# Three engine programs without their loops over batches, a fourth bank for the up products, and silu from tanh

**Profile.** How to read it: one execution, slowest core, us unless ns; L and a number is a source line. 1 busy time by engine, 2 the same in 40 slices (tenths; PEclk the granted TensorE clock), 3 DMA queues, 4 the chain that set the end, 5 groups by cost and what they waited for, 6 DMA issues and landing times. The chain is left out here.

```text
span 1416.7 us, 25732 instructions
## 1 busy us (share of the span) xinstructions
PE 1306.6 (92%) x8860; PEld 601.1 (42%) x8860; DVE 520.5 (37%) x1629; ACT 1125.7 (79%) x1306; POOL 177.3 (13%) x286
## 2 busy tenths in 40 slices
PE   7689999999998999999999899999977799889996
PEld 4322333332332333333233233333326687777775
DVE  4402013213232322322232133221326677777776
ACT  4569999999998999999899999999973344444442
POOL 0000010011001001100100100010011232233223
PEclk9989999999999999999999999999998899999998
DMA  6415203112310401131040213101100000000000
GB/s 206 148 32 168 61 27 114 36 36 72 105 34 28 123 27 59 49 105 35 28 123 28 61 46 105 34 27 38 31 0 1 8 16 8 15 15 15 7 15 23
DMA packets 38807, 74.68 MB, mean 53 GB/s; under 512 B 4000, under 2 KB 23328, under 8 KB 38688
## 3 DMA queue, kind: packets, MB, share of 16 engines
q1 hardware_dynamic: 37536, 68.90, 16.2%
q10 hardware_dynamic: 1152, 4.19, 0.8%
HBM read 39.53 MB, written 33.55 MB: 52 GB/s over the span
## 5 line engine op out<-in xcount | busy, mean ns | idle before, releaser
L864 ACT ACTIVATE p_sb<-psum 128x1024 f32<-128x1024 f32 x1024 | 942.9, 1080 | 36.6 <-PE psum L774 34.5
L790 PE MATMUL psum<-p_sb,v_w 128*32 128x512 f32 x4096 | 553.2, 612 | 0.7 <-ACT p_sb L864 0.7
L774 PE MATMUL psum<-q_sb,k_sb 32*128 32x512 f32 x2048 | 374.3, 500 | 25.8 <-ACT p_sb L864 22.1
L774 PEld LDWEIGHTS psum<-q_sb,k_sb 32*128 32x128 f32 x2048 | 162.2, 183 | 406.4 <-ACT p_sb L864 381.9
L1095 ACT ACTIVATE act_h<-psum 128x512 f32<-128x512 f32 x128 | 75.7, 598 | 131.5 <-PE psum L1019 131.3
L894 DVE COPY o_sb<-psum 128x512 f32<-128x512 f32 x64 | 44.3, 692 | 361.3 <-PE psum L790 361.3
L1119 DVE SCALAR_TENSOR_TENSOR acc<-psum,comb,acc 128x128 f32<-128x128 f32 x512 | 144.1, 345 | 34.5 <-PE psum L1042 25.9
L1042 PEld LDWEIGHTS psum<-e,act_h 128*128 128x128 f32 x1024 | 134.9, 194 | 11.9 <-issue 2.6
L1042 PE MATMUL psum<-e,act_h 128*128 128x128 f32 x1024 | 137.7, 278 | 0.0
L790 PEld LDWEIGHTS psum<-p_sb,v_w 128*32 128x32 f32 x4096 | 81.1, 108 | 128.5 <-issue 125.7
L1019 PE MATMUL psum<-xh,w_hi 128*128 128x512 f32 x192 | 94.9, 494 | 36.9 <-DVE silu L1142 29.2
(11 more groups left out here) (102 smaller groups left out, 835.1 us busy)
## 6 DMA issues: line engine op xcount, KB each, us to landing
q_sb<-q_rows SPq DMA_DIRECT2D x32, 512.0 KB, 3.9
q_rows<-parts SPq DMA_DIRECT2D x24, 512.0 KB, 4.9
k_rows<-parts SPq DMA_DIRECT2D x24, 512.0 KB, 5.1
k_sb<-k_rows SPq DMA_DIRECT2D x128, 96.0 KB
x_sb<-in_xT ACTq DMA_DIRECT2D x8, 512.0 KB, 4.8
q_rows<-bound SPq DMA_DIRECT2D x8, 512.0 KB, 4.2
x_t<-in_x SPq DMA_DIRECT2D x16, 256.0 KB, 3.7
result<-o_t SPq DMA_DIRECT2D x16, 256.0 KB, 2.3
```

Of the source, the lines that this page charges most:

```text
L774: mm = pe.matmul(psum[:, 2 * slot(p) + hh], k_sb[rows, u, t * P:(t + 1) * P].bitcast(F32R), q_sb[rows, u, c * NC:(c + 1) * NC].bitcast(F32 ...
L790: mm = pe.matmul(psum[32 * j:32 * j + 32, 6 + o % 2], v_w[:, u, t, j, :], p_sb[:, s % EXP_SLOTS, j, :], start=(t == 0), stop=(t == NT - 1))
L864: act.activation(p_sb[:, s % EXP_SLOTS, 2 * pair:2 * pair + 2, :], psum[:, 2 * slot(p):2 * slot(p) + 2, :], ACT.Exp).then_inc(exps, 1)
```

**Starting point.**

- time, median of 3: 1421.29 us (1420.65 to 1421.34)
- the profiled execution: 1418.3 us, span 1416.7 us
- PE busy: 1306.6 us (92%)
- ACT busy: 1125.7 us (79%)
- DVE busy: 520.5 us (37%)
- 70 to 560 us (attention): PE, ACT, DVE busy of 490 us: 473.3, 468.5, 106.0 us
- 1250 to 1350 us (experts): PE, ACT, DVE busy of 100 us: 91.4, 44.7, 75.6 us
- granted TensorE clock in these two: 0.98, 1.00
- exps (line 864): 1024, 942.9 us busy

**Computes.**

```python
attn = softmax(einsum('bhnd,bhmd->bhnm', q * scale, k))
x = layernorm(x + (einsum('bhnm,bhmd->bhnd', attn, v) merged) @ w_proj + b_proj)

shared_out = (silu(xf @ sw1) * (xf @ sw3)) @ sw2          # 128 -> 256 -> 128
s = sigmoid(xf @ router_w.T)                              # top 2 of s + bias, gates normalised
h = gelu(einsum('nd,edh->neh', xf, ew1))                  # 8 experts, 128 -> 128
routed_out = einsum('ned,ne->nd', einsum('neh,ehd->ned', h, ew2), comb)
x = layernorm(x + shared_out + routed_out)
```

**Patch.** In attention and in the expert stage the programs of TensorE, ScalarE and VectorE call `unrolled` in place of `rounds`, so every batch is written out and every wait compares with a constant. The programs of SyncE and GpSimd keep their loops. Up products use four banks, gelu outputs four slots. The gate activation is tanh(x/2) in place of sigmoid(x), and VectorE forms (tanh + 1) times x, then 0.5 times that times the other product. Bank 1, which the last batch's projection and router had used, is now an up bank; they share bank 0 with its transposes.

```diff
@@ attention: tensor, scalar and vector programs, each
-                rounds(pe, B, body)
+                unrolled(B, body)
...
@@ experts
-            act_h = sb("act_h", [P, 3, NC], ctx=ctx)
+            act_h = sb("act_h", [P, 4, NC], ctx=ctx)
-            H_BANKS = (2, 3, 4)
+            H_BANKS = (1, 2, 3, 4)
...
-                    wait(pe, *up_free(it, u, n - 3))
+                    wait(pe, *up_free(it, u, n - 4))
-                        mm = pe.matmul(psum[:, H_BANKS[n % 3]], w[:, cols], x_part[:, u],
+                        mm = pe.matmul(psum[:, H_BANKS[n % 4]], w[:, cols], x_part[:, u],
...
                             if first and n == 1:
+                                pe.wait_ge(sig_out, m)
                                 turn_attn(pe, m, 0)
                             if first and n == 2 * SB - 1:
-                                project(pe, m, 1, range(CT))
+                                project(pe, m, 0, range(CT))
...
                             if first and n == UPS - 2:
-                                router(pe, m, 1, range(CT))
+                                router(pe, m, 0, range(CT))
...
-                            act.activation(sig[:, s % 2], psum[:, H_BANKS[2 * s % 3]], ACT.Sigmoid).then_inc(sig_h, 1)
+                            act.activation(sig[:, s % 2], psum[:, H_BANKS[2 * s % 4]], ACT.Tanh,
+                                           scale=0.5).then_inc(sig_h, 1)
...
-                            user = e - 3 if e >= 3 else max(range(e, E, 3)) - E - 1
+                            user = e - 4 if e >= 4 else e - 4 - 1
...
-                            dve.tensor_tensor(silu[:, s % 2], psum[:, H_BANKS[2 * s % 3]], sig[:, s % 2],
-                                              ALU.mult).then_inc(silu_out, 1)
+                            dve.scalar_tensor_tensor(out=silu[:, s % 2], in0=sig[:, s % 2], scalar=1.0,
+                                                     in1=psum[:, H_BANKS[2 * s % 4]],
+                                                     op0=ALU.add, op1=ALU.mult).then_inc(silu_out, 1)
...
-                            dve.tensor_tensor(gated[:, s], psum[:, H_BANKS[(2 * s + 1) % 3]], silu[:, s % 2],
-                                              ALU.mult).then_inc(gated_out, 1)
+                            dve.scalar_tensor_tensor(out=gated[:, s], in0=silu[:, s % 2], scalar=0.5,
+                                                     in1=psum[:, H_BANKS[(2 * s + 1) % 4]],
+                                                     op0=ALU.mult, op1=ALU.mult).then_inc(gated_out, 1)
```

More of the change, by code:

```diff
@@ L865, in body @@
                                            psum[:, 2 * slot(p):2 * slot(p) + 2, :], ACT.Exp).then_inc(exps, 1)
-                rounds(act, B, body)
+                unrolled(B, body)
             @block.vector
@@ L916, in body @@
                         assert chain.k == FRONT_STEPS
-                rounds(dve, B, body)
+                unrolled(B, body)
         with ExitStack() as ctx:
@@ L1041, in fall @@
                         if n:
-                            mm = pe.matmul(y[:, t], act_h[:, (n - 1) % 3, tok], e2[:, n - 1], start=True, stop=True)
+                            mm = pe.matmul(y[:, t], act_h[:, (n - 1) % 4, tok], e2[:, n - 1], start=True, stop=True)
                         else:
@@ L1091, in body @@
                             act.wait_ge(up, count(it, CH * UPS, UPS * u + 2 * SB + e + 1))
-                            user = e - 3 if e >= 3 else max(range(e, E, 3)) - E - 1
+                            user = e - 4 if e >= 4 else e - 4 - 1
                             wait(act, down, count(it, CH * DOWNS, DOWNS * u + user + 2))
-                            act.activation(act_h[:, e % 3], psum[:, H_BANKS[(2 * SB + e) % 3]],
+                            act.activation(act_h[:, e % 4], psum[:, H_BANKS[(2 * SB + e) % 4]],
                                            ACT.Gelu).then_inc(gelu_out, 1)
@@ L1098, in body @@
                             act.wait_ge(logits, EARLY + u + 1)
-                            act.activation(sg[:], psum[:, 1, 0:CT * E].rearrange("p (t e) -> p t e", e=E),
+                            act.activation(sg[:], psum[:, 0, 0:CT * E].rearrange("p (t e) -> p t e", e=E),
                                            ACT.Sigmoid).then_inc(sig_out, 1)
-                rounds(act, B, body)
+                unrolled(B, body)
             @block.vector
@@ L1154, in body @@
                         if first:
-                            first_sum(dve, fronts, m, u, 1)
+                            first_sum(dve, fronts, m, u, 0)
                         take_comb(it, u)
```

**Estimate beforehand.** Attention was taken as bound by ScalarE's exps, the expert chunks by a cycle through VectorE. From 1421.3 us, 20.7 for seams, 7.9 for chunks and 1 for banks and tanh gave 1391.7 us, range 1385 to 1398.

**After the run.** The kernel now needs 2.5% less time.

| | before | after |
|---|---|---|
| time, median | 1420.97 us (4 executions, 1418.75 to 1421.34) | 1384.36 us (4 executions, 1384.16 to 1384.53) |
| the profiled execution | 1418.3 us, span 1416.7 us | 1384.5 us, span 1382.3 us |
| PE, ACT, DVE busy | 1306.6, 1125.7, 520.5 us | 1288.6, 1087.6, 519.6 us |
| waits of exps for scores (line 864) | 36.6 us | 17.8 us |
| waits of up products for silu (line 1019) | 29.2 us | 2.8 us |

The ratio is 0.9745, with a 95% interval from 0.9729 to 0.9762: faster.

What follows compares the result with a forecast made beforehand.

Steps and rivals of the forecast that it cites:

- Attention: Attention's loop over batches: five back edges cost 20.7 us, some 4.1 us each; writing out returns nearly all.
- Written-out code is not fetched more slowly: Middle batches of attention: long straight code is fetched in time, as the gapless first and last batches show.
- strongest way to a slower time: Attention's middle batches: code fetched no faster than at a seam, 20.7 us stay and come again, 1434 us; slower 0.02.
- The chunks: Expert stage: looped chunks take 20.10 us, a written-out one 19.38 us; eleven times 0.72 us returns 7.9 us.
- the yardstick: Expert stage: the chunk written out at the end, 19.38 us, taken as the length of a written-out chunk.
- Banks and tanh at 1 us: Expert stage: a fourth bank moves one up product out of the shared down product's way, 1 us; tanh brings little.
- The sum: Whole kernel: 1421.3 - 20.7 - 7.9 - 1 = 1391.7 us.

**Why the prediction was wrong by a little, and right in its main cause.**

It forecast 1391.7 us with a range from 1385 to 1398; the change took 1384.36 us. The cause it named is the one that the runs showed: the gain comes from writing out the programs of TensorE, ScalarE and VectorE. With that alone, three banks and the sigmoid kept, the kernel took 1385.05 us, and the kernel before, measured beside it, 1421.12 us.

**Attention: right.** The forecast was that the five back edges of the loop over batches (the places where an engine goes back to the start of the loop) cost 20.7 us and that straight code would return nearly all of it. The stage gave back 21.6 us. The small excess is some 0.08 us in each stretch of 64 exps and one activation of the router (59.19 us for 59.27), of which the stage has 13: ScalarE takes up its exps 0.09 us after the start of the router's activation where it took 0.16. How the break at a back edge, the seam, comes to 4 us the forecast left open. With only TensorE's program written out 20.3 of the seams' 21.4 us stayed, with only ScalarE's they came to 24.5 us, and with both written out they were gone (ten stretches in 591.9 us, down from 613.4). So either engine's loop alone is enough. Over the five seams TensorE stood still for 3.2 to 3.7 us at its back edge, in the kernel with ScalarE's program written out, and ScalarE for 1.2 to 2.3 us at its own, in the kernel with TensorE's written out, against the 0.92 us of one exp; the other engine ran dry. Behind the standstill at each of these seams TensorE's granted clock fell to 0.50, the 1.2 GHz level, and it was back at 1.00 only some 3 to 7 us later. While it is low eight matmuls take 1.94 us for 1.06 and cannot keep up with the exps. The Trainium skill, "TensorE: Matmul & The Clock Gate", Part 1, says that the low clock is the default state and that activity releases it; these traces agree, with 0.50 behind each of these standstills and 1.00 once the matmuls had run on. What it is in a back edge that stops an engine no run separates.

**Written-out code is not fetched more slowly: right.** The forecast's strongest way to a slower time was that straight code of all batches would be fetched no faster than at a back edge. No gap of that kind shows in the changed kernel: every stretch is 59.17 to 59.21 us.

**The chunks: the step that failed, by its size.** The forecast priced what the loop adds to a chunk of 512 tokens in the expert stage at 0.72 us, 7.9 us for eleven. Measured are 1.05 us and 11.5 us. With these 3.6 us in the sum it would have been 1388.1 us, and the measured time would lie inside a range of the same width. The fault was the yardstick. The 19.38 us that stood for a written-out chunk ran from ScalarE's conversion of x at 1360.49 to the one at 1379.87, and until 1368.03 us VectorE was still in the last pass of the loop, with its slower additions. The interval from VectorE's statistics at 1379.91 to its next at 1398.95, which has only written-out code in it, was in the same trace before: 19.04 us, and the changed kernel's chunks take 19.05. VectorE's rows there:

```profile
1363.16 4.87 DVE L1119 SCALAR_TENSOR_TENSOR acc<-psum,comb,acc 128x128 f32<-128x128 f32 x16
...
1379.91 0.87 DVE L545 BATCH_NORM_STATS2 st<-acc 128x6 f32<-128x128 f32 x4
...
1398.95 0.87 DVE L545 BATCH_NORM_STATS2 st<-acc 128x6 f32<-128x128 f32 x4
```

That VectorE was the engine to look at was right: with its program alone written out the eleven chunks took 209.9 us of the 221.1 before. Chunks that cross no back edge were 0.84 us longer each in the loop (19.89 us, six of them), those that cross one 0.47 us more (20.36 us, five). By the code the 0.84 us go with waits against registers; the trace shows them as time between VectorE's instructions.

**Banks and tanh at 1 us: small as forecast, but not for the reason given.** Beside the kernel with only the programs written out they changed the median by 0.7 us, from 1385.05 to 1384.36 us, less than its executions differ, and the eleven chunks by 0.14 us. The 1 us was to come from moving an up product out of the way of the shared down product. It was not in the way: the down product starts 0.83 us after VectorE's second gated product starts, and did so 0.84 us after it before. What held is that the path runs over VectorE's additions, silu and gated products. Taking 22 table loads of 1.28 us off ScalarE in these chunks changed nothing, and adding the 1 to the tanh in VectorE's product cost nothing, 0.69 us for 0.69. What the forecast missed besides is that with the loops kept this half of the change costs 5.8 us (1426.9 against 1421.1 us): TensorE's waits are gathered into one of 1.8 us before the shared down product, and in three of the eleven chunks that product then ran at the low clock, 3.7 us for 2.05. That is 4.9 us, where the two profiled executions differ by 5.6 us.

**The sum.** Of the 7.3 us that were missed, the chunks are 3.6, attention 0.9 and the rest of the trace 0.3 (1.3 us for the 1 us put at banks and tanh). Then 0.3 us are the median of before, 1421.29 when the forecast was made and 1420.97 with the fourth execution. The last 2.2 us lie between the gain in spans, 34.4 us, and that in medians, 36.6: the profiled execution before, which the terms were read from, took 1418.3 us, 2.7 us less than the median. Whether a trace of a median execution would have shown a longer loop no run tells.

**Open:** why the seams of an unchanged attention stage cost 21.4 us in the trace before and 28.3 us in that of the kernel with VectorE's expert program written out. What the traces show is where the 7 us are: TensorE's longest standstills at the five seams add up to 20.0 us instead of 15.7, and the low clock behind them lasts some 7 us at four of the five seams instead of at one. No run here varied where the loop's code lies.

**What to carry to other kernels.**

A loop's back edge stopped TensorE for 3.2 to 3.7 us, ScalarE for 1.2 to 2.3 us and VectorE, in the expert stage, for 0.5 us. It matters where another engine runs dry in that time or where the engine is the bottleneck itself. Look for a periodic break in a row that is otherwise unbroken, and write out every engine that takes part in the handover, since leaving one of the two in its loop kept 20 us or more. Where an engine waits on its own last result again and again, compare the time between its instructions in looped and in written-out code; and take as a yardstick for written-out code only an interval that lies in it from end to end. Another buffer in front of a wait that does not move gathers the idle time of TensorE into one piece; here that came with the low clock in three chunks of eleven, and with a slower kernel as long as the loops stayed.

**What the runs showed of the hardware that was not expected.**

- The length of one standstill does not say whether TensorE's clock falls. With banks and tanh in the loops it fell to 0.51 after 1.78 to 1.79 us in three of eleven chunks, and not in the other eight, with 1.76 to 1.79 us. In the changed kernel it stayed at 1.00 with 1.53 to 1.55 us. At one seam of attention, with TensorE's program written out, it fell to 0.50 although the longest standstill there was 0.85 us, with others of 0.75 and 0.32 us beside it.
- Tanh needed no table load, either after the exps of attention or beside gelu: from the fourth chunk on the changed kernel has none. The Trainium skill, "ScalarE: Activation LUTs", table sets, lists tanh with exp, which the trace bears out (the first tanh at 1041.57 has no load before it). A load took 1.283 us and the activation after it followed at once.
- In the loop, where its waits compare with registers, VectorE took 0.07 us more for each group of four additions (6.13 and 5.77 us for five groups) and 0.15 us more from the start of a product to that of the one that depends on it (0.88 and 0.73 us), with nothing of it in any instruction's duration.
- VectorE's two-scalar product of 128x512 from PSUM takes the same 0.69 us as the plain product.
